# Near keys on 128 rows, an earlier last rescale, and down products as three one-pass terms in a fused attention and FFN kernel

### Which function is being tuned?

```python
# attention, per head: S is 64 x 64
y_t = r_t @ (S + u * k_t^T v_t)
S   = diag(exp(-exp(w_t))) @ S + k_t^T v_t
...
yn = groupnorm(y) * gamma + beta
attn = (yn * silu(g_in @ Wg.T)) @ Wo.T

# feed-forward, I = 704
h = silu(q(xn) @ q(w_gate).T) * (q(xn) @ q(w_up).T)
ffn = q(h) @ q(w_down).T          # q: FP4 rounding in blocks of 16
out = x + attn + ffn
```

### What does the change do?

There are three parts. `near` is multiplied on 128 rows against a new copy of the values, `vlow`, whose rows 64 to 127 are zero; ScalarE writes its lower half from PSUM ahead of the usual copy. The copy of `near`'s upper half to `far` moves ahead of the fourth silu on ScalarE, and the last rescale of the queries moves ahead of the fourth feed-forward product on VectorE. The down product becomes three `float32r` products for each tile of rows: ScalarE's copies now write the high parts, and VectorE subtracts them from PSUM to get the low parts, for the weights once and for the hidden values at each of the four down products of a chunk.

```diff
         wgu_lo = sb("wgu_lo", [P, HALVES, 2 * I], F32R)
-        wdn = sb("wdn", [P, KT, C])
+        wdn_hi = sb("wdn_hi", [P, KT, C], F32R)
+        wdn_lo = sb("wdn_lo", [P, KT, C], F32R)
+        hxt_hi = sb("hxt_hi", [P, KT, P], F32R)
+        hxt_lo = sb("hxt_lo", [P, KT, P], F32R)
...
         far = sb("far", [P, UNITS, HS])
+        vlow = sb("vlow", [P, HBS, 2, HS])
         ktok = sb("ktok", [P, HALVES * B, P])
...
             def down(step, b):
-                pe.wait_ge(s_hxt, before(step, 4) + b + 1)
-                for t in range(KT):
+                pe.wait_ge(s_hlo, before(step, 4) + b + 1)
+                terms = [(hs, ws, t) for t in range(KT) for hs, ws in ((hxt_hi, wdn_hi), (hxt_hi, wdn_lo), (hxt_lo, wdn_hi))]
+                for n, (hs, ws, t) in enumerate(terms):
                     w = P if t < KT - 1 else REST
-                    mm = pe.matmul(dn, hxt[0:w, t, :], wdn[0:w, t, :], start=(t == 0), stop=(t == KT - 1))
+                    mm = pe.matmul(dn, hs[0:w, t, :], ws[0:w, t, :], start=(n == 0), stop=(n == len(terms) - 1))
                 mm.then_inc(s_dn, 1)
...
                     pe.wait_ge(s_wev, g)
+                    pe.wait_ge(s_wlo, g)
                 to = ft if g % 2 or g >= GU_GROUPS else gu
...
                         u = q * HBS + hb
-                        pe.matmul(to[0:HS, q * HS:(q + 1) * HS], near[0:HS, u, :], vv[0:HS, n, q], start=False, stop=(hb % 4 == 3 and q == 1))
+                        pe.matmul(to[0:HS, q * HS:(q + 1) * HS], near[:, u, :], vlow[:, n, q], start=False, stop=(hb % 4 == 3 and q == 1))
                         mm = pe.matmul(to[HS:L, q * HS:(q + 1) * HS], far[:, u, :], vv[:, n, q], start=False, stop=(hb % 4 == 3 and q == 1))
...
                     pe.wait_ge(s_wev, len(weight_groups))
+                    pe.wait_ge(s_wlo, len(weight_groups))
...
+            def keep_upper(step):
+
+                act.wait_ge(s_keep, before(step, KEPT) + 2)
+                if later(step):
+                    act.wait_ge(s_ymm, before(step))
+                act.copy(far[HS:P], near[HS:P]).then_inc(act_own, act_did.one())
+
             def keep_far(step):
-                act.wait_ge(s_keep, before(step, KEPT) + 2)
-                act.copy(far[HS:P], near[HS:P]).then_inc(act_own, act_did.one())
                 act.wait_ge(s_lev, through(step, 7))
...
                 elif tiles[-1][1] == P:
-                    act.mul(wdn[:, 0:n, :], src[:, 0:n * C].rearrange("p (t c) -> p t c", c=C), 1.0 / 6.0).then_inc(s_wev, 1)
+                    act.mul(wdn_hi[:, 0:n, :], src[:, 0:n * C].rearrange("p (t c) -> p t c", c=C), 1.0 / 6.0).then_inc(s_wev, 1)
                 else:
-                    act.mul(wdn[:, KT - n:KT - 1, :], src[:, 0:(n - 1) * C].rearrange("p (t c) -> p t c", c=C), 1.0 / 6.0).then_inc(act_own, act_did.one())
-                    act.mul(wdn[0:REST, KT - 1, :], src[0:REST, (n - 1) * C:n * C], 1.0 / 6.0).then_inc(s_wev, 1)
+                    act.mul(wdn_hi[:, KT - n:KT - 1, :], src[:, 0:(n - 1) * C].rearrange("p (t c) -> p t c", c=C), 1.0 / 6.0).then_inc(act_own, act_did.one())
+                    act.mul(wdn_hi[0:REST, KT - 1, :], src[0:REST, (n - 1) * C:n * C], 1.0 / 6.0).then_inc(s_wev, 1)
...
                     act.wait_ge(s_dn, before(step, 4))
-                act.copy(hxt[:, 0:KT - 1, :], ft[:, 0:(KT - 1) * P].rearrange("p (t n) -> p t n", n=P)).then_inc(act_own, act_did.one())
-                act.copy(hxt[0:REST, KT - 1, :], ft[0:REST, (KT - 1) * P:KT * P]).then_inc(s_hxt, 1)
+                act.copy(hxt_hi[:, 0:KT - 1, :], ft[:, 0:(KT - 1) * P].rearrange("p (t n) -> p t n", n=P)).then_inc(act_own, act_did.one())
+                act.copy(hxt_hi[0:REST, KT - 1, :], ft[0:REST, (KT - 1) * P:KT * P]).then_inc(s_hxt, 1)
...
                     act.wait_ge(s_vb, before(step))
+                act.copy(vlow[0:HS], pair[0][0:HS].rearrange("p (n q j) -> p n q j", q=2, j=HS)).then_inc(act_own, act_did.one())
                 act.copy(vv[:], pair[0][:].rearrange("p (n q j) -> p n q j", q=2, j=HS)).then_inc(s_v, 1)
...
                 keep_block(step, 5)
+                keep_upper(step)
                 silu(step, 3)
...
                                 wgu_hi[at].rearrange("p h (j c) -> p j h c", c=P).bitcast(F32), ALU.subtract).then_inc(s_wlo, 1)
+
+            def weight_low_down(g):
+
+                v.wait_ge(s_wev, g + 1)
+                _, tiles = weight_groups[g]
+                n = len(tiles) // 2
+                whole = n if tiles[-1][1] == P else n - 1
+                at = slice(0, whole) if whole == n else slice(KT - n, KT - 1)
+                ins = v.scalar_tensor_tensor(wdn_lo[:, at, :], ft[:, 0:whole * C].rearrange("p (t c) -> p t c", c=C), 1.0 / 6.0,
+                                             wdn_hi[:, at, :].bitcast(F32), ALU.mult, ALU.subtract)
+                if whole < n:
+                    ins.then_inc(dve_own, dve_did.one())
+                    ins = v.scalar_tensor_tensor(wdn_lo[0:REST, KT - 1, :], ft[0:REST, whole * C:n * C], 1.0 / 6.0,
+                                                 wdn_hi[0:REST, KT - 1, :].bitcast(F32), ALU.mult, ALU.subtract)
+                ins.then_inc(s_wlo, 1)
+
+            def hidden_low(step, b):
+                v.wait_ge(s_hxt, before(step, 4) + b + 1)
+                if b or later(step):
+                    v.wait_ge(s_dn, before(step, 4) + b)
+                v.tensor_tensor(hxt_lo[:, 0:KT - 1, :], ft[:, 0:(KT - 1) * P].rearrange("p (t n) -> p t n", n=P),
+                                hxt_hi[:, 0:KT - 1, :].bitcast(F32), ALU.subtract).then_inc(dve_own, dve_did.one())
+                v.tensor_tensor(hxt_lo[0:REST, KT - 1, :], ft[0:REST, (KT - 1) * P:KT * P], hxt_hi[0:REST, KT - 1, :].bitcast(F32),
+                                ALU.subtract).then_inc(s_hlo, 1)
...
                 y_bonus(prev)
+                hidden_low(prev, 0)
                 shift_mix(step)
...
                     head_stats(step + 1)
+                hidden_low(prev, 1)
                 ffn_product(prev, 5)
...
                 head_norm(step)
+                hidden_low(prev, 2)
                 decay_tree(step)
...
             def finish(step):
+                hidden_low(step, 0)
                 y_bonus(step)
...
                 add_down(step, 0)
+                hidden_low(step, 1)
                 ffn_product(step, 5)
...
                 ffn_row(step, 3)
+                hidden_low(step, 2)
                 gated(step)
...
                 add_attention(step)
+                hidden_low(step, 3)
                 add_down(step, 3)
...
                 keep_level(step, 0)
+                if tail:
+                    hidden_low(step - 1, 3)
                 keep_level(step, 1)
...
                 row_normalise(step, 0)
+                last_queries(step)
+                if not tail:
+                    weight_low_down(GU_GROUPS)
+                    weight_low_down(GU_GROUPS + 1)
                 ffn_product(step, 3)
-                last_queries(step)
                 ffn_round(step, 0)
...
             pool.memset(state[:], 0.0)
+            pool.memset(vlow[:], 0.0)
             pool.memset(near[:], 0.0).then_inc(s_pinit, 1)
...
```

More of the change, by code:

```diff
@@ L187, in build @@
         assert end <= GU_PIECES * PIECE
-        hxt = in_raw(KT * P).rearrange("p (t c) -> p t c", c=P)
         ot = in_raw(B * C).rearrange("p (b c) -> p b c", c=C)
@@ L213, in build @@
         s_bon, s_up, s_msk, s_y, s_gnvar, s_state = sem("s_bon"), sem("s_up"), sem("s_msk"), sem("s_y"), sem("s_gnvar"), sem("s_state")
-        s_xql, s_wlo, s_sdec = sem("s_xql"), sem("s_wlo"), sem("s_sdec")
+        s_xql, s_wlo, s_sdec, s_hlo = sem("s_xql"), sem("s_wlo"), sem("s_sdec"), sem("s_hlo")
         s_hnorm, s_habs, s_xnorm, s_xabs = sem("s_hnorm"), sem("s_habs"), sem("s_xnorm"), sem("s_xabs")
```

### What did one profiled run look like?

The page is one execution under the profiler, slowest core; times in us unless marked ns, Lnnn a source line. Parts: engine busy times, 40 slices in busy tenths (PEclk is TensorE's granted clock), DMA queues, the critical chain, the costliest instruction groups (busy, mean ns, idle before and its releaser), DMA issues. The chain is left out here.

```text
span 797.7 us, 16469 instructions
## 1 busy us (share of the span) xinstructions
PE 708.9 (89%) x7002; PEld 521.7 (65%) x7002; DVE 567.6 (71%) x925; ACT 299.1 (37%) x540; POOL 274.0 (34%) x165
## 2 busy tenths in 40 slices
PE   0395679999999999999999999999999999999976
PEld 0142668578776677568766777568757777568755
DVE  1799755887679776887678775878678774877534
ACT  1133053343436252442436253543526253523211
POOL 1465203631254214531264224431263123440230
PEclk9987687999899998999899998999899998999789
DMA  6200000000000000000000100000000000000000
GB/s 204 94 0 1 2 2 1 1 27 29 2 0 1 28 29 1 1 27 30 2 0 1 29 29 1 1 27 29 2 0 1 2 29 1 1 1 29 1 1 26
DMA packets 14088, 13.80 MB, mean 17 GB/s; under 512 B 2048, under 2 KB 13760, under 8 KB 14016
## 3 DMA queue, kind: packets, MB, share of 16 engines
q1 hardware_dynamic: 14016, 12.76, 5.0%
HBM read 8.56 MB, written 4.19 MB: 16 GB/s over the span
## 5 line engine op out<-in xcount | busy, mean ns | idle before, releaser
L1315 POOL TENSOR_TENSOR xx<-xx,xnt 128x1024 f32<-128x1024 f32 x32 | 80.6, 2519 | 87.1 <-DVE xx L1008 87.1
L383 PE MATMUL ft<-wdn,raw 128*128 128x256 f32 (+1 forms) x384 | 99.2, 402 | 3.5 <-ACT raw L754 3.5
L1321 POOL TENSOR_TENSOR raw<-hv,hsc 128x704 f32<-128x704 f32 x32 | 44.3, 1385 | 159.1 <-DVE hv L924 159.1
L350 PE MATMUL gu<-wgu_hi,xqt_hi 128*128 128x352 f32 x256 | 94.3, 368 | 4.2 <-DVE hv L1023 4.2
L341 PE MATMUL pair<-xx,wproj 128*128 128x512 f32 x192 | 89.4, 616 | 3.5 <-POOL xx L1315 3.5
L383 PEld LDWEIGHTS ft<-wdn,raw 128*128 128x128 f32 (+1 forms) x384 | 70.7, 195 | 27.8 <-issue 16.0
L350 PE MATMUL gu<-wgu_lo,xqt_hi 128*128 128x352 f32 x256 | 84.2, 329 | 0.0
L350 PE MATMUL gu<-wgu_hi,xqt_lo 128*128 128x352 f32 x256 | 83.8, 327 | 0.0
L1080 DVE TENSOR_TENSOR rk_all<-rk_all,dt 128x1024 f32<-128x1024 f32 x48 | 58.9, 1226 | 25.3 <-PE pair L419 25.0
L753 ACT COPY raw<-ft 128x640 f32<-128x640 f32 x32 | 22.2, 692 | 139.9 <-PE ft L376 139.9
L733 ACT ACTIVATE sg<-gu 128x352 f32<-128x352 f32 x64 | 29.6, 463 | 113.6 <-PE gu L350 112.2
(11 more groups left out here) (146 smaller groups left out, 1347.6 us busy)
## 6 DMA issues: line engine op xcount, KB each, us to landing
xl<-in_x SPq DMA_DIRECT2D x8, 512.0 KB, 3.8
out<-raw SPq DMA_DIRECT2D x8, 512.0 KB, 2.8
raw<-in_w_gu SPq DMA_DIRECT2D x1, 1408.0 KB, 10.1
wproj<-in_w_proj SPq DMA_DIRECT2D x1, 1280.0 KB, 7.0
raw<-in_w_dn SPq DMA_DIRECT2D x1, 704.0 KB, 10.1
wblora<-in_b_lora SPq DMA_DIRECT2D x10, 32.0 KB, 1.9
walora<-in_w_lora SPq DMA_DIRECT2D x1, 160.0 KB, 3.1
wtdb<-in_td_b SPq DMA_DIRECT2D x2, 64.0 KB, 2.2
```

What stands on the lines that cost most here:

```text
L350: mm = pe.matmul(gu[:, part * 512:part * 512 + HI], xs[:, k, b * L:(b + 1) * L], ws[:, k, c0:c0 + HI], start=(n == 0), stop=(n == len(term ...
L383: mm = pe.matmul(dn, hxt[0:w, t, :], wdn[0:w, t, :], start=(t == 0), stop=(t == KT - 1))
L1315: pool.tensor_tensor(x3, x3, xnt0, ALU.add).then_inc(s_xx, 1)
L1321: pool.tensor_tensor(blocked(hx[:, b % 2, :]), row_blocks(b), bcast(hsc[:, b % 2, 0, :], BLOCK), ALU.mult).then_inc(s_hx, 1)
```

### How fast was the old version?

| | us |
|---|---|
| median of 3 runs (796.16 to 798.96) | 798.94 |
| the profiled execution | 799.46 |
| its span | 797.7 |
| TensorE matmul busy (89%) | 708.9 |
| VectorE busy (71%) | 567.6 |
| ScalarE busy (37%) | 299.1 |
| GpSimd busy (34%) | 274.0 |
| mean granted TensorE clock, share of full speed | 0.932 |
| all 384 down records (line 383) | 99.2 |
| all 256 far records (line 471) | 48.7 |
| VectorE, start of the attention sum (484.30) to end of the first down sum (492.83), one chunk | 8.5 |

### What was expected?

TensorE was taken to bound the chunk boundary: 13.8 us removed a chunk, VectorE's charge leaving about 9; seven boundaries give 63 us, the last recurrence some 8, the first chunk costs 2: about 69 us less, 730 us, range 710 to 752.

### What happened to the run time?

New time over old: 0.9395, so faster.

The changed kernel takes 749.47 us (median of 4 runs, 746.96 to 751.58) against 797.71 us of the kernel before (4 runs): a ratio of 0.9395, 95% interval 0.9356 to 0.9434, so 48 us less. The time lies inside the stated range of 710 to 752, at its upper end; the predicted saving was 69 us. The profiled execution took 750.59 us, its span is 748.8 us.

A forecast was written before the change was run, and what follows sets the result against it.

The forecast's parts named there:

- Near and far products: Recurrence at a chunk boundary: the 64 records take 2.3 us at the key-value products' pace, not 9.33, so 7.0 us go.
- The clock: Behind the near and far products: without the granted clock's fall to 0.62, 2.3 us more saved a chunk.
- The last rescale: Before the state products: moving the rescale removes TensorE's idle, 1.3 us a chunk.
- The down product: Four times a chunk: 18 one-pass products of 256 columns take about 2.2 us against 2.95, saving 0.8 us each.
- Given back to VectorE: Subtractions for the down products: about 4 us charged before the next transposes, 1 us in the middle of the chunk.
- the boundaries: Seven chunk boundaries: about 9 us saved at each, 63 us together.
- The last chunk: Last recurrence, after the seven boundaries: gives some 8 us.
- The first chunk: First chunk: the weights' lower parts cost 2 us.
- The strongest way to the other side: Near products keep their pace, down products waiting for VectorE cost over 3 us a chunk: about 808 us; slower 0.03.

### Why the forecast of 69 us became 48

The main cause of the gain is that TensorE no longer takes turns between row sizes: before, every 64-row near product stood between two 128-row far products. This alone is worth all of the 48 us and more. With near on 128 rows and nothing else changed the kernel took 742.87 us instead of 798.64, and with only the order changed, all near products and then all far products, 738.35 us in one run. The down products in one-pass terms took time away from this gain: alone they made the kernel slower by 12.3 us (810.91), and taking them out of the changed kernel made it faster by 6.1 us (743.33). So the forecast came near by its largest term, which was right; the other two parts, counted at 4.5 us a chunk before the charge, left the kernel slower than the first part alone (749.47 against 742.87 us).

**Near and far products, forecast 7.0 us a chunk.** Right: from 9.33 to 2.01 us in the chunk that the forecast read, 7.4 in the median. It was read from the key-value products of the same chunk, which have the same columns and only one row size. The Trainium skill, page "TensorEngine Tiling (Array Packing)", section "Key Properties", says that changing the tiling mode, and not just the tile, drains TensorE. The trace agrees: where the two row sizes took turns, the next product started after 0.26 us at full clock (in the trace a float32 product is two records), and 16 near or 16 far products without turns took 2.0 us, 0.125 us each.

**The clock, forecast 2.3 us a chunk behind the near and far products.** Right in kind, 1.65 us in size. Within the turns, where the profile shows TensorE busy without a gap, the clock had fallen to a mean of 0.62, and in the next 3 us, with the transposes behind them, it was 0.50 (1.2 GHz). The windows view of the kernel before, TensorE's busy us first and the clock behind POOL's:

```profile
572.00:575.00 3.00, 3.00 (x16) 2.73 (x16) 2.09 (x3) 0.62 (x2) 0.00 (x0) 0.50 0.03 5
```

With near on 128 rows alone the stretch from the recurrence's end to the key-value products shrank from 8.04 to 6.39 us with the same work in it, and the clock stood at 1.00. The fall also cost something within the turns: 32 products, each started 0.257 us after the last, are 8.2 us (an estimate) of the 9.33, so 1.1 of the 7.3 us saved there are the clock's.

**The last rescale, forecast 1.3 us.** The wait of 1.27 us before the state products went, but beside the near products it is worth nothing: 743.33 us with the rescale and ScalarE's copy moved, 742.87 without (both with near on 128 rows and the float32 down product). In one chunk of each, TensorE was idle for 1.1 us less with the move but busy for 1.4 us more with the same matmuls, at a mean clock of 0.98 and not 1.00. So the trace shows the saved wait, and the clock took it back.

**The down product, forecast 2.2 us each against 2.95.** It measured 2.53, against 2.88 or 2.98 before from start to next start, so 0.4 us saved and not 0.8. Scaling one-pass products of 352 columns to 256 gave the pace inside, 0.12 us each, but left out the last tile of 64 rows: going over to it, its first product and going back take about 0.1 us more each. Inside the chunks the shorter products do pay: the seven took 571.45 us with the split and 578.11 without it, in one execution of each, part of it by the clock.

**Given back to VectorE, forecast about 5 us a chunk.** About 4.6 us by the terms as measured: 7.4 + 1.65 + 1.3 + 4 x 0.4 = 12.0 us removed, and a chunk that is 7.4 us shorter. The 1.57 us before the first down product and the 1.67 us behind it are most of it. The mechanism was right; its stretch from the attention sum to the first down sum is 8.5 us by the two times that the forecast names, and not 8.4. That VectorE sets the pace there is shown by two kernels that differ by 2.0 us in their near and far products (2.01 and 4.01 us) and have the same chunk, 81.83 us. So the boundaries gave 53.4 us and not 63: fewer microseconds were removed than counted, while the charge was about right.

**The last chunk, forecast a gain of 8 us.** This is the step that failed, in its direction too. The stretch from the last state products to the end grew from 59.2 to 61.1 us. The forecast gave it the recurrence's gain and charged the subtractions nothing there, where no next chunk's work fills TensorE. With near on 128 rows alone the stretch did shrink by 9.3 us, to 49.9. With the split each of the four last down products waited for VectorE, 9.7 us in all (without the subtractions two of them waited for ScalarE's copy, 3.6 us), and the mean clock of the stretch was lower. Taking only these subtractions and their waits out, with TensorE's products left in number and size, made the stretch 52.3 us and the kernel 740.75, 8.7 us less: 3.5 us are fewer waits, 5.3 us are the same records at a higher clock. The Trainium skill, page "TensorE: Matmul & The Clock Gate", section "Why this matters for your kernels", asks that no long idle gaps stand between bursts of matmuls, or throughput drops by the clock. The trace agrees in part: the waits here were up to 3.9 us long and the mean clock of the stretch was 0.74, against 0.82 without the subtractions; but in the kernel where only the order of near and far was changed, waits of 3.5 and 3.1 us in the last stretch left the clock at 1.00, and there the measurement decides.

**The first chunk, forecast 2 us lost.** Right: the first state products start 2.6 us later, and 2.45 of them come back with the float32 down product.

The strongest way to the other side, an unchanged pace with down products that cost over 3 us a chunk, did not come: the pace changed, and the split on its own cost nothing in a chunk (88.77 against 88.67 us) but 3.2 us at the start and 7.9 us at the end.

What stays open: the order alone was timed in one run, so that it is faster than near on 128 rows (738.35 and 742.87 us) is not shown; by the traces the two differ by 2.8 us in the last stretch, at a mean clock of 1.00 and 0.93, and by nothing in a chunk. Why the clock fell behind a wait of 2.36 us in one kernel, and not behind one of 2.22 us in another or behind the 1.57 and 1.67 us of the changed kernel, was not tried either. So that the subtractions lower the clock in the last chunk is measured, and by which of their waits is open.

### What carries over to other kernels?

Look for matmuls of different row counts that take turns in the instruction order; grouping them by row count, or padding the short ones with zero rows, was worth 7% of the time here; the grouping costs no other engine any work, the padding one small copy a chunk. A split into one-pass products that moves 1 us to VectorE to save 0.4 us on TensorE did not pay here: it gained a little inside the chunks and lost more at both ends. Price such a change at the start and in the last chunk by themselves: there nothing overlaps the new waits, and in the last chunk here the lower clock took more (5.3 us) than the waits did (3.5 us). A wait removed from TensorE is not yet time saved either, as the clock can take it back.

### What did the runs show of the hardware?

- Turns between products on 64 and on 128 rows, 64 columns each: 0.26 us from start to start at full clock. In groups of one row count: 0.125 us, the same for 64 as for 128 rows.
- Products on 128 rows that take turns between the two column halves overlap: 64 records took 2.01 us, while 32 near records (on 64 rows) and then 32 far records (on 128), each group within one half, took 2.0 us apiece.
- The granted clock can fall while the profile shows no gap on TensorE: in the turns between row sizes its mean was 0.62, and 0.50 in the 3 us behind, with TensorE 3.00 of 3.00 us busy in both. And it can stay up over a wait: 1.00 in a last stretch with waits of 3.5 and 3.1 us.
- A `float32r` product of 256 columns followed the last one after 0.12 us; one of 352 columns after 0.16 us. Going from a tile of 128 rows to one of 64, the next of 256 columns followed after 0.21 us.
